# Attention steps with three instead of two probability chunks turned by VectorE and through DRAM

**Trace summary.** How to read it: one execution, slowest core, us unless ns; L and a number is a source line. 1 busy time by engine, 2 the same in 40 slices (tenths; PEclk the granted TensorE clock), 3 DMA queues, 4 the chain that set the end, 5 groups by cost and what they waited for, 6 DMA issues and landing times.

```text
span 1337.5 us, 23874 instructions
## 1 busy us (share of the span) xinstructions
PE 1314.1 (98%) x7240; PEld 1139.0 (85%) x7240; DVE 997.6 (75%) x2232; ACT 773.5 (58%) x1561; POOL 913.3 (68%) x1097
## 2 busy tenths in 40 slices
PE   8999999989999999999999999999999999999998
PEld 6788877878888888888888888888888888888886
DVE  4644431868888888888788888888888888887876
ACT  4744310366665666666666666666666666655564
POOL 0333143478897778777877887788778777877762
PEclk9999999989999999999999999999999999999999
DMA  8666575335666555656565555556555655555545
GB/s 197 221 235 214 196 266 184 75 120 172 157 163 183 144 159 157 199 146 166 151 185 159 152 166 175 167 154 174 165 162 152 183 150 165 155 143 144 143 158 189
DMA packets 266216, 225.62 MB, mean 169 GB/s; under 512 B 149254, under 2 KB 226183, under 8 KB 262919
## 3 DMA queue, kind: packets, MB, share of 16 engines
q1 hardware_dynamic: 262024, 190.91, 49.9%
q0 software_dynamic: 4096, 33.56, 7.3%
HBM read 185.07 MB, written 72.89 MB: 193 GB/s over the span
## 4 chain that ended last, share of the span: by engine, by line
PE 89%; DVE 5%; issue 2%; POOL 1%; ACT 1%; DMA 1%; SPq 0%; DVEq 0%; POOLq 0%; ACTq 0%
PE ps L1308 26%; PE ps L1310 26%; PE ps L1309 26%; PE ps L1585 6%; PE ps L1495 2%; POOL prob L688 1%; PE ps L1330 1%; DVE w_lo L962 1%; PE ps L1501 1%; DVE prob L1234 0%; DVE prob_turned L1192 0%; PE ps L1408 0%; DMA xT<-in_xT 0%; PE ps L1407 0%; DVE wq_lo L962 0%
## 5 line engine op out<-in xcount | busy, mean ns | idle before, releaser
L1234 DVE CUSTOM_DVE_ANT_0 prob<-ps,row_mask,neg_scale 128x640 f32<-128x640 f32 x256 | 223.8, 883 | 57.2 <-PE ps L1310 51.3
L909 ACT ACTIVATE prob<-prob,neg_max 128x640 f32<-128x640 f32 x256 | 213.0, 832 | 76.4 <-DVE neg_max L1234 76.0
L688 POOL TENSOR_SCALAR prob<-prob,row_inv 128x640 f32<-128x640 f32 x256 | 202.6, 805 | 43.0 <-DVE row_inv L1242 39.5
L655 POOL TENSOR_TENSOR pT_lo<-pT_lo,pT_hi 128x1024 fp32r<-128x1024 f32 x63 | 152.3, 2417 | 77.2 <-ACT pT_hi L709 77.2
L592 POOL DMA_DIRECT2D kv_rows<-in_kv x128 | 62.7, 490 | 150.2 <-issue 107.9
L1308 PE MATMUL ps<-kT_hi,qT_hi 128*128 128x320 f32 x512 | 159.4, 311 | 2.8 <-DVE kT_lo L962 2.1
L1310 PE MATMUL ps<-kT_hi,qT_lo 128*128 128x320 f32 x512 | 158.8, 310 | 0.0
L1309 PE MATMUL ps<-kT_lo,qT_hi 128*128 128x320 f32 x512 | 158.8, 310 | 0.0
L1308 PE MATMUL ps<-pT_hi,v_hi 128*128 128x512 f32 x320 | 131.4, 411 | 0.0
L709 ACT ACTIVATE qT_hi<-ps 128x512 fp32r<-128x512 f32 x64 | 38.4, 601 | 158.5 <-PE ps L1495 158.5
L1310 PE MATMUL ps<-pT_hi,v_lo 128*128 128x512 f32 x320 | 126.3, 395 | 0.0
(11 more groups left out here) (248 smaller groups left out, 3775.6 us busy)
## 6 DMA issues: line engine op xcount, KB each, us to landing
kv_rows<-in_kv POOLq DMA_DIRECT2D x128, 256.0 KB, 4.6
prob_rows<-prob_turned SPq DMA_DIRECT2D x63, 512.0 KB, 2.6
pT_lo<-prob_rows SPq DMA_DIRECT2D x252, 128.0 KB, 2.8
k_in<-kv_rows SPq DMA_DIRECT2D x256, 64.0 KB, 3.2
v_in<-kv_rows SPq DMA_DIRECT2D x64, 256.0 KB, 3.6
wq_in<-in_wq SPq DMA_DIRECT2D x32, 384.0 KB, 4.3
row_mask<-mask_rows SPq DMA_DIRECT2D x64, 160.0 KB, 3.7
w_in<-in_w SPq DMA_DIRECT2D x9, 1024.0 KB, 5.9
```

The source lines that it names most:

```text
L655: gp.tensor_tensor(late(pTl), f32(late(pTl)), f32(late(pTh)), ALU.subtract).then_inc(s_ll, 1)
L688: gp.tensor_scalar(prob[:, h, :], prob[:, h, :], row_inv[:, h:h + 1], 1.0, ALU.mult, ALU.mult).then_inc(s_pn, 1)
L909: act.activation(prob[:, h, :], prob[:, h, :], ACT.Exp, bias=neg_max[:, h:h + 1], scale=-1.0, accum_out=row_sum[:, h:h + 1]).then_inc(s_e, 1)
L1234: dve.tensor_tensor_reduce(out=prob[:, h, :].rearrange("p (k n) -> p k n", k=2), in0=ps[:, bank:bank + 2, 0:KHALF], in1=row_mask[u][:].rea ...
```

**Starting point.**

| | before |
|---|---|
| time, median of 3 | 1337.74 us (1335.81 to 1337.76) |
| profiled execution | 1339.2 us, span 1337.5 us |
| TensorE (PE) busy | 1314.1 us, 98% of the span |
| VectorE (DVE) busy | 997.6 us, 75% |
| GpSimd (POOL) busy | 913.3 us, 68% |
| ScalarE (ACT) busy | 773.5 us, 58% |
| mean granted TensorE clock | 0.997 |

**Reference program.**

```python
q = _rope(_rmsnorm(x @ Wq.T, q_norm_w), pos)      # 32 heads of 128
k = _rope(_rmsnorm(x @ Wk.T, k_norm_w), pos)      # 8 heads
v = x @ Wv.T
k_all = concat([k_cache[block_table], k], axis=1) # 512 + 128 keys
v_all = concat([v_cache[block_table], v], axis=1)
scores = einsum('bqhd,bkhd->bhqk', q, k_all) * SCALE
probs = softmax(where(valid, scores, -1e30), axis=-1)
o = einsum('bhqk,bkhd->bqhd', probs, v_all)
x = x + o.reshape(b, s, HQ * D) @ Wo.T
```

**Patch.**

`LATE` goes from 2 to 3: three chunks are turned by VectorE, stored, loaded, and split by ScalarE and GpSimd, and TensorE turns two. GpSimd normalises three heads, ScalarE the fourth. TensorE attends to the late chunks after all four chunks of the next query projection instead of after two. On VectorE the rotary terms of the queries come ahead of the late turning; on GpSimd `rotate` comes ahead of `normed_key`. The output projection is split: the products with the high part of the attended values run first, the turning of the next queries and key comes between, then the products with the low part. In the second block and the start of the third, waits and orders are changed, and some tiles are moved: one pair of tiles more holds the first steps' input, and the first projection is put ahead of the last part of the second block's output. The bodies of `late_hi`, `late_lo` and `bounce_late` are not touched; they follow `LATE`.

```diff
-LATE = 2
+LATE = 3
...
-        prob_turned = at("prob_turned", 93184, [P, D // PAGE, LATE, QH, PAGE], F32)
+        prob_turned = at("prob_turned", 91136, [P, D // PAGE, LATE, QH, PAGE], F32)
...
             def step(i, g, w, b, u):          # GpSimd
...
                     late_lo(number(gp, n - 1))
...
-                for h in range(QH):
+                for h in range(QH - 1):
                     form_wait(gp)
                     gp.wait_ge(s_ri[h], n)
                     gp.tensor_scalar(prob[:, h, :], prob[:, h, :], row_inv[:, h:h + 1], 1.0, ALU.mult,
...
                 keys(n)
+                rotate(n)
                 normed_key(n)
-                rotate(n)
                 values(n, 1 - u)
...
+            def last_head(n):                 # ScalarE
+                h = QH - 1
+                act.wait_ge(s_ri[h], n)
+                act.activation(prob[:, h, :], prob[:, h, :], ACT.Copy, scale=row_inv[:, h:h + 1]).then_inc(s_pna, 1)
...
                     project(n, 1 - u)
+                    last_head(n)
+                    square_queries(n)
                     keys(n)
                     attended(n)
                     values(n, 1 - u)
...
-                    square_queries(n)
...
             def turn_late(n):                 # VectorE
 
-                dve.wait_ge(s_pn, n * QH)
+                dve.wait_ge(s_pn, n * (QH - 1))
+                dve.wait_ge(s_pna, n)
                 for k, c in enumerate(LATE_CHUNKS):
...
                     rope_k(n, shifted(b, 1), 1 - u)
+                    rope_q(n, shifted(b, 1))
                     turn_late(n)
                     attended(n)
-                    rope_q(n, shifted(b, 1))
+                    square_sums(n)
...
+            block2_out(0)                     # TensorE
+            block2_out(1)
+            turn_queries(0)
             for b in range(B):
+                pe.wait_ge(s_r1, C + min(b + 1, C))
                 if b >= 4:
                     pe.wait_ge(s_seed, b - 3)
...
                     next_kv((2, 3))
-                    project_q(next_w, (0, 1), next_xs)
+                    project_q(next_w, range(C), next_xs)
 
                 if not is_step(n, 1):
                     pe.wait_ge(s_ll, n - 1)
                     for c in LATE_CHUNKS:
                         ins = mm3(ps[:, 6, :], both(v[1 - u], c), late_cols(c), False, c == LATE_CHUNKS[-1])
                     ins.then_inc(s_pv, 1)
-                if not last:
-                    project_q(next_w, (2, 3), next_xs)
-
                 chunks = early_chunks(last)
...
-                        if k == 0:
-                            pe.wait_ge(s_pn, n * QH - (QH - 1 - h))
+                        if k == 0 and h < QH - 1:
+                            pe.wait_ge(s_pn, n * (QH - 1) - (QH - 2 - h))
+                        elif k == 0:
+                            pe.wait_ge(s_pna, n)
...
-                pe.wait_ge(s_otl, n)
+                pe.wait_ge(s_oth, n)
                 pe.wait_ge(s_acc, n)
                 pe.wait_ge(s_wol, g * QH + QH)
-                project_out(1 - w if is_row(b, 0) and not is_step(g, 0) else w)
+                project_out_hi(wo_set)
                 if not last:
                     turn_queries(n)
                     turn_key(n)
+                pe.wait_ge(s_otl, n)
+                project_out_lo(wo_set)
```

More of the change, by code:

```diff
@@ L131, in cond_resid_kernel @@
         x2 = [pair(f"x2_{c}", hi, lo, [P, T])
-              for c, (hi, lo) in enumerate(((115712, 77824), (81920, 53248), (57344, 97280), (45056, 49152)))]
+              for c, (hi, lo) in enumerate(((115712, 77824), (81920, 53248), (57344, 97280), (36864, 176128)))]
         hgh, hgl = pair("hg", 89088, 93184, [P, T])
@@ L157, in cond_resid_kernel @@
         v = [pair("v0", 74752, 77312, [P, KC, D]), pair("v1", 79872, 82432, [P, KC, D])]
+        xs1 = pair("xs1", 40960, 43008, [P, C, S])
+        q_terms0 = [at("q_a0", 172032, [P, QH, D], F32), at("q_b0", 174080, [P, QH, D], F32)]
         xs_of = [pair("xs_even", 64768, 66816, [P, C, S]), pair("xs_odd", 84992, 87040, [P, C, S])]
         q_a = at("q_a", 89088, [P, QH, D], F32)
-        q_b = at("q_b", 91136, [P, QH, D], F32)
-        q_rot = at("q_rot", 147456, [P, QH, D], F32)
+        q_b = at("q_b", 147456, [P, QH, D], F32)
         k_a = at("k_a", 121856, [P, D], F32)
@@ L245, in cond_resid_kernel @@
         s_vnh = sem("v_new_hi")
+        s_pna = sem("last_head_prob_ready")
         s_kms, s_kpow = sem("k_mean_square"), sem("k_rstd_ready")
@@ L344, in wq_split_late, with first_new_wq @@
             return is_step(g, 0) and is_row(b, B - 2)
+        def first_new_wq(g, b):
+            return is_step(g, 0) and is_row(b, B - 1)
         def pieces(g, b):
@@ L423, in load_wq @@
                         sp.wait_ge(s_wqd, g * 64 + 32)
+                    if c == 2 and g == 1:
+                        sp.wait_ge(s_q, 2)
                     sp.dma_start(wq_in[w][:, c], ap["wq"][g, :, c]).then_inc(s_wqd, 16)
@@ L479, in _ @@
             sp.wait_ge(s_mst, 16)
+            store_xs(0, xs0)
+            store_xs(1, xs1)
             sp.wait_ge(s_r1, 2 * C)
@@ L482, in _ @@
             load_mask(1, 1)
-            store_xs(0, xs0)
-            store_xs(1, xs_of[1])
             sp.wait_ge(s_page[1], (B - 2) * NPP * 16)
@@ L491, in group @@
                         sp.wait_ge(s_xst, 64)
+                        sp.wait_ge(s_qtt, 1)
                     else:
@@ L634, in rotate @@
                 gp.wait_ge(s_qab, n + 1)
-                gp.tensor_tensor(q_rot[:], q_a[:], q_b[:], ALU.add).then_inc(s_qr, 1)
+                terms = q_terms0 if is_step(n, 0) else (q_a, q_b)
+                gp.tensor_tensor(terms[0][:], terms[0][:], terms[1][:], ALU.add).then_inc(s_qr, 1)
             def query_scale(n):
@@ L663, in _ @@
             xs_lo(0, 0, xs0)
-            normed_key(0)
+            xs_lo(1, 1, xs1)
+            split_wo(0, 0, range(QH))
             gp.wait_ge(s_mst, 16)
             rotate(0)
+            query_scale(0)
+            normed_key(0)
             keys(0)
-            query_scale(0)
             values(0, 0)
-            xs_lo(1, 1, xs_of[1])
-            split_wo(0, 0, range(QH))
             def w3_lo(b):
@@ L812, in _ @@
             act.activation(route[:, 5, :, 0], route[:, 4, :, 0], ACT.Exp).then_inc(s_gexp, 1)
+            act.wait_ge(s_wqd, 64)
+            for c in range(C):
+                copy(wq[0][0][:, c], wq_in[0][:, c]).then_inc(s_wqh, 1)
             for t in range(2):
@@ L869, in attended @@
                 copy(oTh[:], ps[:, 6, :]).then_inc(s_oth, 1)
-            split_wq(0, 0, range(C))
             act.wait_ge(s_ang, 2)
@@ L875, in _, with seed_acc @@
             act.activation(angle[:, 5], angle[:, 3], ACT.Sin).then_inc(s_sin, 1)
+            split_wo(0, 0, range(QH))
             act.wait_ge(s_r1, C)
             xs_hi(0, 0, xs0)
-            project(0, 0)
-            values(0, 0)
[L880 to L887, removed]
+            xs_hi(1, 1, xs1)
+            square_queries(0)
+            def seed_acc(b):
+                act.wait_ge(s_xtt, b + 1)
+                copy(acc[:, b, :], ps[:, b % 4, :]).then_inc(s_seed if b + 1 < B else s_acc, 1)
+            act.wait_ge(s_l1, 2 * C)
+            project(0, 0)
+            act.wait_ge(s_qtt, 1)
+            copy(qTh[:], ps[:, 4, :]).then_inc(s_qth, 1)
+            for b in range(2):
+                seed_acc(b)
+            keys(0)
+            for b in range(2, 6):
+                seed_acc(b)
+            act.wait_ge(s_knt, 1)
+            copy(kTh[:, L:], ps[:, 5, 2 * D:3 * D]).then_inc(s_knh, 1)
+            for b in range(6, B):
+                seed_acc(b)
+            values(0, 0)
             def w3_hi(b):
@@ L973, in split_b_up @@
             def split_b_up(f, r):
-                dve.wait_ge(s_bh, f * 2 + 2)
+                dve.wait_ge(s_bh, f * 2 + 1)
                 lo(b_up[r][part(2)], b_in[:, one(f)].rearrange("p o j w n -> p (o j) w n"),
@@ L1081, in _, with reduced @@
             bias, logit, top, eq1, gap, gexp, w_a, w_b, eq2, gate = (route[:, k] for k in range(10))
+            n_freq = D // 2
+            def reduced(k, quarter):
+                turns = angle[:, 1]
+                link(dve.tensor_scalar(turns, angle[:, 0], 0.15915494309189535, quarter, ALU.mult, ALU.add))
+                link(dve.tensor_scalar(turns, turns, ROUND, ROUND, ALU.add, ALU.subtract))
+                link(dve.scalar_tensor_tensor(angle[:, k], turns, -TWO_PI_HI, angle[:, 0], ALU.mult, ALU.add))
+                link(dve.scalar_tensor_tensor(angle[:, k], turns, -TWO_PI_MID, angle[:, k], ALU.mult, ALU.add))
+                link(dve.scalar_tensor_tensor(angle[:, k], turns, -TWO_PI_LO, angle[:, k], ALU.mult, ALU.add))
+                link(dve.tensor_scalar(angle[:, k], angle[:, k], quarter * 6.283185307179586, PI_SAFE, ALU.add, ALU.min))
+                dve.tensor_scalar(angle[:, k], angle[:, k], -PI_SAFE, None, ALU.max).then_inc(s_ang, 1)
```

(76 more changed lines are left out.)

**Estimate beforehand.** TensorE bounds the kernel before; after, a ring through DRAM of about 17.1 us, 1.3 us above the step before, adds 82 us over 63 steps, less some 5 us at the start: 1414 us, range 1370 to 1445 us.

**Effect.** The edit cost 13.9% of the run time.

The time went from 1337.54 us (median of 4) to 1524.89 us (median of 4, 1519.18 to 1526.86): a ratio of 1.139, 95% interval 1.137 to 1.142. That is 187 us slower, where 76 us were predicted (1414 us).

The account below looks back on a forecast made before the run.

Parts of the forecast that it names:

- TensorE would stop being the limit: Steady step: TensorE, 98% busy before, shrinks to about 15.4 us of own work and waits for the ring through DRAM.
- four turnings fewer: TensorE: 4 of 12 turnings leave each step, at 0.12 us each saving about 0.45 us a step, 28 us in 63 steps.
- the ring had only 0.63 us to spare, and would set the step: Late chunks through DRAM: GpSimd idles 0.63 us before normalising; the ring grows from about 15.2 to about 17.1 us.
- the sum: Ring growth per step: turning +0.65, high part +0.45, low part +1.15, store and loads +0.5, less 0.8 us on GpSimd.
- the transfers: Store and loads of the late chunks: +0.5 us for both together, with half as many bytes again.
- the head that left GpSimd: GpSimd's normalisation: one head less gives 0.8 us back to the ring each step.
- The engines' terms: Late chunks: turning 1.29 to about 1.95 us (+0.65), high part 1.06 to 1.5 (+0.45), low part 2.42 to 3.6 (+1.15).
- the start would give back some 5 us: Changed start of the kernel: may give back some 5 us of waits.

**Why the prediction had the direction and the mechanism, and missed the size.**

**The main cause.** The changed kernel is slower because the trip of the late probability chunks through DRAM (the chunks that VectorE turns and that are loaded back for the next step) became longer than TensorE's work of a step, and it closes a ring from step to step: normalise, turn on VectorE, store, load, copy the high part on ScalarE, and only then ScalarE's exponentials and GpSimd's normalisation of the next step. The step went from 15.92 to 18.91 us, and 62 times 2.99 us are the 185 us by which the span grew. With two late chunks again and every other edit kept, the kernel took 1366.57 us instead of 1524.89, so 158 of the 187 us belong to the third chunk. With three chunks still turned and split, but only two chunks' bytes stored and loaded, it took 1388.21 us, so 137 us come with the larger size of the two transfers.

**That TensorE would stop being the limit** was right. The prediction let it save 0.45 us a step by four turnings fewer; four times the 0.12 us that it read for each are 0.49 rather than 0.45, and the groups of turnings give 0.34 us (1.47 before, 1.13 after). None of that showed: TensorE's wait for the low part of the late chunks took its place, 121.0 us in 62 waits. TensorE's busy time even rose, from 1314.1 to 1348.8 us with 252 instructions fewer, while its weight loads fell from 85% to 74% of the span. The Trainium skill, in "Trainium Kernel Development and Optimization", section "Performance Expectations", calls matmul busy time a bad metric of how near a kernel is to its roofline, and the share of weight loads a good one; this trace agrees in that the matmuls' busy time rose by 34.7 us while there were fewer of them; as shares of the span both fell, from 98 to 89% and from 85 to 74%.

**That the ring had only 0.63 us to spare, and would set the step,** was right: the idle time ahead of normalisation was 0.61 us on average and is 0 after.

**The term of the sum that failed is the transfers.** The prediction let the ring grow by 1.95 us; it grew by 3.60, from 15.31 (a step less the idle time) to 18.91. Store and loads together were put at +0.5 us for half as many bytes again. Measured were +0.51 us for the store, and +1.55 us for the four loads, from 4.26 to 5.81 us between their issue and ScalarE's copy: 2.06 us in all, 1.56 more than estimated, or 97 us in 62 steps. Nearly all of the loads' part is their own size: moving 512 instead of 768 KB took 1.49 us off that leg and 1.47 us off the step. Holding back the loads that are issued right behind took only 0.30 us off the leg and 0.27 off the step, so contention with those is the small part.

The four loads pay for the size one after the other. Counted from the first issue, they landed at 2.54, 3.14, 3.67 and 4.25 us before and at 2.84, 3.75, 4.85 and 5.78 us after (means over all steps): 0.30 us more for the first, and 0.98 instead of 0.57 us from each to the next. The page before held a warning:

```profile
pT_lo<-prob_rows SPq DMA_DIRECT2D x252, 128.0 KB, 2.8
...
v_in<-kv_rows SPq DMA_DIRECT2D x64, 256.0 KB, 3.6
```

Other loads of 256 KB from this queue took 3.4 to 4.3 us (medians), so an estimate halfway is 0.3 to 0.75 us more for one load of 192 KB alone, where the sum had 0.5 us for the store and all four loads.

The Trainium skill, in "DMA: Bandwidth & Descriptors", section "Anatomy of one DMA — SWDGE (gpsimd) path", gives a transfer about 2.0 us of fixed time and bytes / 436e9 s beside it, for transfers that GpSimd issues. An estimate by that page is 0.6 us for 256 KB more, on each of the two legs. The store, issued by SyncE, comes near it, at +0.51 us; the four loads do not, at +1.55 us.

**A branch of the ring was left out.** The prediction let GpSimd's low part and normalisation lead to the next turning, and took 0.8 us off for the head that left GpSimd; with the turning's +0.65 the leg from normalisation to store should have gone from 4.61 to about 4.45 us. It went to 4.81. Beside GpSimd's branch (low part, three heads: 851.78 to 857.71 us in one step) runs ScalarE's (four exponentials, the fourth head, the squares) and then VectorE's rotary terms, and the turning stands behind those: it started at 857.86. On average over 62 rounds it started 0.45 us after GpSimd's last head, and 0.06 us after it before the change. With the turning put first the leg was 4.40 us, the step 18.37, and the time 1491.66 us. So 33 of the 187 us went with this place in the queue of VectorE.

**The engines' terms held.** Turning, up to the store, went from 1.32 to 1.91 us (+0.59, predicted +0.65), the high part from 1.06 to 1.49 (+0.43, predicted +0.45), though the leg from it to the low part grew by 0.31 only, from 1.26 to 1.57, and the low part went from 2.42 to 3.47 (+1.05, predicted +1.15).

**That the start would give back some 5 us** was too much. The first scores began at 276.48 us instead of 278.15. The first normalisation came 5.8 us earlier (281.39 instead of 287.19), but at the second one 1.6 us of that were left (302.36 instead of 304.00).

**What the prediction did not have** is that the edits other than the third chunk cost time by themselves. With two late chunks they made the kernel 29 us slower, and nothing of that went when the late turning was put first (1368.54 us, 2.3% above the kernel before). The chain there runs from the end of the query projection through the squares of the queries and the copy and low part of the cached keys to the rotated key, for which TensorE waits in every step (0.36 us on average, 23.2 us in all). That chain is shown by the trace; what each of the edits in it costs was not measured. There one round of this second ring took 16.4 us; with three chunks the first ring's 18.9 us lie above it.

**What to carry to other kernels.**

Look for rings that close from one step to the next, and add up their legs from the timeline: an engine that is busy for 98% of the span says nothing of how far the next ring lies below it, and here it was 0.6 us. Before work is moved onto such a ring, price every leg, the transfers with the landing times that the page has for the next larger size, and for each of several loads in a row, and follow every branch between two legs, since a branch through other engines' queues can end later than the one that was counted. Work that leaves the busiest engine gains at most what the second longest ring leaves open.

**What was not expected of the hardware.**

- A store of 512 KB took 3.24 us until it had landed and the loads could start when cut into 1 KB pieces, and 2.62 us in pieces of 4 KB; 768 KB in pieces of 6 KB took 3.27 us. The cut cost about as much as half the bytes again.
- The granted clock was lower in the changed kernel, where TensorE waited in nearly every step. The windows of the whole attention stage, before and after (busy time of each engine, granted clock, DMA share, GB/s):

```profile
280.00:1290.00 1010.00, 1003.95 (x5806) 887.71 (x5805) 834.03 (x1986) 639.60 (x1389) 806.61 (x922) 1.00 0.57 161
```

```profile
277.00:1475.00 1198.00, 1039.21 (x5567) 879.41 (x5566) 838.28 (x1993) 662.39 (x1395) 815.98 (x855) 0.96 0.60 163
```

The clock fell from 1.00 to a mean of 0.96: 1.2 instead of 2.4 GHz was granted for 7% of the stage, in 23 stretches, ahead of which TensorE had been idle for 1.9 to 5.4 us. TensorE's busy time in the stage rose by 35 us for fewer matmuls. It did not set the time: between the first and the last normalisation the chain that ended last lies on TensorE for only 10 of 1195 us. With only 512 KB moved each way, the store in pieces of 4 KB, TensorE waited less (42.9 us for the rotated keys and 12.8 us for the late low part), the same stage had 1.00 again, and as many matmuls were busy for 1003 us.
